# Experts image by image, with the second image's routing and the first image's outputs between the expert tiles

**Profile.** One profiled execution on the slowest core, in us unless ns is written; L12 is line 12 of the kernel. 1 busy time (PEld: TensorE's weight loads), 2 busy tenths in 40 slices (PEclk: granted clock), 3 DMA queues, 4 the chain that ended last, 5 costly groups with the idle time before them and its releaser, 6 DMA issues.

```text
span 2517.8 us, 60421 instructions
## 1 busy us (share of the span) xinstructions
PE 2002.7 (80%) x20124; PEld 1895.6 (75%) x20125; DVE 1633.9 (65%) x4385; ACT 1255.2 (50%) x2704; POOL 1086.1 (43%) x1444
## 2 busy tenths in 40 slices
PE   5998999999799798878788746552599999999343
PEld 5897999998699797877778645452599999999232
DVE  4586665665577566546566546455577788888665
ACT  4675443333477554544445325332377777777122
POOL 3575223222276513343443432567455566566000
PEclk9998999999799898887888875555799999999555
DMA  4332555666333265555666566553566545544899
GB/s 137 108 95 65 172 153 137 176 169 165 109 107 92 71 195 172 170 180 172 193 187 197 163 220 245 184 176 136 165 205 201 180 153 152 156 148 142 312 366 361
DMA packets 334949, 433.67 MB, mean 172 GB/s; under 512 B 87469, under 2 KB 260141, under 8 KB 333805
## 3 DMA queue, kind: packets, MB, share of 16 engines
q1 hardware_dynamic: 260816, 293.58, 39.6%
q0 software_dynamic: 41024, 97.10, 11.0%
q10 hardware_dynamic: 32913, 40.34, 4.8%
HBM read 277.12 MB, written 159.94 MB: 174 GB/s over the span
## 4 chain that ended last, share of the span: by engine, by line
PE 48%; DMA 14%; issue 12%; DVE 7%; ACT 7%; another core or an unknown queue 4%; POOL 4%; SPq 2%; DVEq 2%; POOLq 1%; ACTq 0%
PE ps_y L420 16%; PE ps_a L420 7%; PE ps_o L1030 6%; DMA out<-o_out 6%; PE ps_b L967 4%; PE ps L420 4%; DMA expert_out<-e_out,dest 4%; POOL taps L2212 2%; POOL expert_out L2302 2%; PE ps_tok L861 1%; PE ps_a L905 1%; PE ps_o L1017 1%; PE ps_r L1143 1%; PE ps_k L1054 1%
## 5 line engine op out<-in xcount | busy, mean ns | idle before, releaser
L420 PE MATMUL ps_y<-cat_hi,wp 128*128 128x288 f32 x2048 | 500.3, 319 | 13.2 <-issue 9.7
L2258 POOL DMA_DIRECT2D patches<-rows_scratch x348 | 194.5, 601 | 599.6 <-PE ps_o L1017 399.2
L2302 POOL DMA_INDIRECT expert_out<-e_out,dest x304 | 316.7, 1042 | 238.8 <-issue 130.3
L420 PEld LDWEIGHTS ps_y<-cat_hi,wp 128*128 128x128 f32 x2048 | 366.5, 201 | 18.9 <-issue 17.7
L2212 POOL TENSOR_TENSOR taps<-taps,g_rows 96x108 f32<-96x108 f32 (+3 forms) x440 | 252.6, 600 | 159.9 <-ACT g_rows L1286 156.0
L420 PE MATMUL ps_y<-cat_lo,wp 128*128 128x288 f32 x1024 | 316.0, 309 | 4.6 <-issue 4.4
L1733 DVE SCALAR_TENSOR_TENSOR cat_lo<-ps_o,cat_hi 128x288 fp32r<-128x288 f32 (+1 forms) x576 | 227.6, 419 | 133.2 <-ACT cat_hi L1377 84.2
L1371 ACT ACTIVATE bands<-ps_b 112x288 f16<-112x288 f32 (+4 forms) x256 | 105.0, 410 | 404.2 <-PE ps_b L967 328.1
L1377 ACT ACTIVATE cat_hi<-ps_o 128x288 fp32r<-128x288 f32 (+1 forms) x576 | 213.1, 384 | 137.5 <-remote 70.3
L1725 DVE SCALAR_TENSOR_TENSOR bands<-ps_b,bands 112x288 f16<-112x288 f32 (+4 forms) x256 | 116.4, 455 | 253.5 <-ACT bands L1371 217.9
L420 PE MATMUL ps<-e_hi,w_now 128*128 128x256 f32 x1216 | 241.8, 282 | 0.9 <-issue 0.9
(11 more groups left out here) (241 smaller groups left out, 4768.1 us busy)
## 6 DMA issues: line engine op xcount, KB each, us to landing
e_x<-expert_in SPq DMA_DIRECT2D x152, 260.0 KB
o_y<-expert_out SPq DMA_DIRECT2D x48, 768.0 KB, 6.8
patches<-rows_scratch SPq DMA_DIRECT2D x160, 192.0 KB
patches<-rows_scratch SPq DMA_DIRECT2D x256, 108.0 KB
patches<-rows_scratch SPq DMA_DIRECT2D x192, 112.0 KB
x_in<-in_x SPq DMA_DIRECT2D x48, 384.0 KB, 3.7
rows_scratch<-rows_st SPq DMA_DIRECT2D x48, 384.0 KB, 4.2
y_scratch<-y_acc SPq DMA_DIRECT2D x48, 384.0 KB
```

The costliest lines, as they stand in the source:

```text
L420: mm = eng.matmul(out, lhs[p], rhs[q], start=start and n == 0, stop=stop and n == 2)
L2258: pool.dma_start(patch_target(s, n), patch_source(m, s, n)).then_inc(patch_pooled[s % RING], 16)
L2302: pool.indirect_dma_start(out=ys_dram, out_offset=bass.IndirectOffsetOnAxis(ap=at, axis=0), in_=e_out[:, u, j], in_offset=None).then_inc(e ...
```

**Starting point.**

- median of 3 runs: 2523.69 us
- profiled execution, its own time: 2519.6 us
- its span: 2517.8 us
- TensorE busy: 2002.7 us (80%)
- VectorE busy: 1633.9 us (65%)
- ScalarE busy: 1255.2 us (50%)
- GpSimd busy: 1086.1 us (43%)
- mean granted TensorE clock: 0.853

**Computes.**

```python
x = x + _L0_conv_ref(_ln_c(x), ...)      # ends in relu(group_norm(projection))
t = _to_tokens(x)
t = t + _L0_ffn_ref(_ln_t(t), ...)       # this is _moe(tokens = _ln_t(t)), below
x = _from_tokens(t, x)

logits = tokens @ router_w.T             # 8 experts
rw, re = top_k(softmax(logits), 2)
rw = rw / maximum(rw.sum(-1), 1e-12)
combine = zeros.at[arange(N)[:, None], re].set(rw)
out = tokens
for e in range(E):
    h = gelu(tokens @ w1[e] + b1[e], approximate=False)
    y = h @ w2[e] + b2[e]
    out = out + combine[:, e:e+1] * y
```

**Patch.** The expert regions, tables and tiles become those of one image: twice 80 tiles (`STREAM`) in place of 152. The stages of routing, experts and outputs become one stream without barriers. Between the parts of the first image's tiles every engine does a step of the second image's routing; from the second image's eighth tile on, every third tile has one output group of the first image. Expert weights are split into high and low parts during the first image's convolution, kept in DRAM, and loaded whole when the convolutions have ended. Tile loads have three buffers in place of two, and residuals of 6 groups instead of 28 are loaded early. The loops are unrolled. The core of the diff, first the sizes and schedules:

```diff
-CAP = TOKENS + S
-ETILES = TOKENS * TOP // S + E
+CAP = PIX + S
+ETILES = PIX * TOP // S + E
+STREAM = IMAGES * ETILES
-EARLY = 28
+EARLY = 6
+EX = 3
+GROUPS_OUT = PIX // TC
...
+        SLOTS = RANK_AT + TP * (CPAIRS - 1) + 1
+        expert_ticks = [4 * 3 + (7 * k_ + 1) // 2 for k_ in range(SLOTS)]
+        plans = (Schedule(conv_ticks), Schedule(expert_ticks))
+        OUT_FIRST = ETILES + 7
+        def out_group_at(n):
+            g = (n - OUT_FIRST) // 3
+            return g if n >= OUT_FIRST and (n - OUT_FIRST) % 3 == 0 and g < GROUPS_OUT else None
```

A tick is a quarter of a tile. Then TensorE, ScalarE, VectorE and GpSimd in the stream:

```diff
+            for n in range(STREAM):
+                first_product(n)
+                routing(1, 4 * n)
+                if n + 2 < STREAM:
+                    turn_in(n + 2)
+                routing(1, 4 * n + 1)
+                g = out_group_at(n - 2)
...
+                if g is not None:
+                    turn_out(g)
...
+                if n:
+                    second_product(n - 1)
+                routing(1, 4 * n + 2)
+                routing(1, 4 * n + 3)
+            second_product(STREAM - 1)
+            for g in range(GROUPS_OUT, 2 * GROUPS_OUT):
+                turn_out(g)
...
+            act.wait_ge(proj_done, 4 * IMAGES * STEPS)
+            act.dma_start(w1[:]..., w_dram[0]...).then_inc(w_loaded_1, 16)
+            act.dma_start(w2[:]..., w_dram[1]...).then_inc(w_loaded_2, 16)
...
+            for n in range(STREAM):
+                hidden(n)
+                routing(1, 4 * n)
+                routing(1, 4 * n + 1)
+                if n + 2 < STREAM:
+                    input_hi(n + 2)
+                routing(1, 4 * n + 2)
+                routing(1, 4 * n + 3)
+                g = out_group_at(n - 2)
+                if g is not None:
+                    write_out(g)
...
+            for n in range(STREAM):
+                hidden_lo(n)
+                routing(1, 4 * n)
+                if n + 2 < STREAM:
+                    input_lo(n + 2)
+                routing(1, 4 * n + 1)
+                if n + 2 < STREAM:
+                    weights(n + 2)
+                routing(1, 4 * n + 2)
+                if n:
+                    output(n - 1)
+                routing(1, 4 * n + 3)
+                g = out_group_at(n)
+                if g is not None:
+                    combine(g)
...
+            for n in range(STREAM):
+                send(n)
+                while thirds < 3 * CPAIRS and scatter_after(thirds // 3, thirds % 3) <= n:
+                    scatter_rows(CPAIRS + thirds // 3, thirds % 3)
+                    thirds += 1
```

More of the change, by code:

```diff
@@ L306, in build @@
[L306 to L319, removed]
+            stats = sbuf(r1, "stats", [128, 2, 4, 6])
@@ L334, in build @@
         with ExitStack() as r1:
[L335 to L339, removed]
+            with ExitStack() as r2:
+                ps_t = psum(r2, "ps_t", [128, 2, CC, 512])
+            with ExitStack() as r2:
+                psum(r2, "routing", [128, 512])
+                ps_g = psum(r2, "ps_g", [128, 2, 256])
+            psum(r1, "first_banks", [128, 2, 512])
             ps_x = psum(r1, "ps_x", [128, 2, CC, S])
@@ L731, in _ @@
                         load_patches(s)
+                    if not m:
+                        for i in range(8):
+                            if s == split_step(i) - 3:
+                                load_weights(i)
+                            if s == split_step(i) + 2:
+                                store_weights(i)
+                        if 20 <= s < 20 + 2 * IMAGES * E and s % 2 == 0:
+                            fill_rest((s - 20) // 2)
                     behind = s - UNITS1 - 18
@@ new lines, in _, with fill_ends @@
+            for n in range((STEPS - UNITS1 - 18 + 1) // 2, 18):
+                store_rows_of(n // 6, n % 6)
+            def fill_ends(r):
+                sp.wait_ge(tabled, r * TABLE_ALL + TABLE_ENDS)
+                for e in range(E):
+                    first = r * XBLOCK + e * CAP
+                    end = sp.value_load(region_end[0:1, r, e:e + 1], min_val=first, max_val=first + PIX)
+                    sp.dma_start(xs_dram[ds(end, S)], a["k_fill"][r, e]).then_inc(filled, 16)
+                sp.wait_ge(filled, 16 * E * (IMAGES + r + 1))
+                for u in range(HELD):
+                    sp.wait_ge(r_scattered[u], 16 * TP * TOP * (CPAIRS // HELD) * (r + 1))
+                sp.wait_ge(tabled, (r + 1) * TABLE_ALL)
@@ L825, in _ @@
+            for g in range(sent, 2 * GROUPS_OUT):
+                load_outputs(g)
         @block.tensor
         def _(pe):
[L828 to L829 removed]
             leave(pe)
@@ L1189, in first_product, with second_product @@
                 mm.then_inc(e_first, 1)
-            def expert(n):
-                return pe.value_load(etable[0:1, 0, ds(n, 1)], min_val=0, max_val=E - 1)
-            def second_product(n, u, e):
-                wait(pe, h_lo_done, n + 1)
+            def second_product(n):
+                u = n % 2
+                r, i = divmod(n, ETILES)
+                e = pe.value_load(etable[r][0:1, 0, i:i + 1], min_val=0, max_val=E - 1)
+                pe.wait_ge(h_lo_done, n + 1)
+                after(pe, e_out_done, n - 1)
                 for j in range(S // 128):
@@ new lines, in relu_block, with keep_slot @@
+            def relu_block(j):
+                r = j // BLOCKS
+                act.wait_ge(r_loaded[j % RX], 32 * (j // RX + 1))
+                for c in range(CC):
+                    last = act.activation(r_y[:, j % RY, c], r_y[:, j % RY, c], ACT.Relu,
+                                          bias=gn_bias[:, r, c:c + 1], scale=gn_scale[:, r, c:c + 1])
+                last.then_inc(r_relu, 1)
+            def keep_slot(r, k):
+                p = r * CPAIRS + k // TP
+                if k < ITILES:
+                    act.wait_ge(r_tok, r * ITILES + k + 1)
+                    if r and k == 0:
+                        act.wait_ge(tabled, TABLE_ALL)
+                    if k % TP == 0 and p >= HELD:
+                        act.wait_ge(r_scattered[p % HELD], 16 * TP * TOP * (p // HELD))
+                    last = act.activation(r_ln[:, p % HELD, k % TP, 0:C], ps_k[:, 0:C], ACT.Copy)
+                    if k % TP == TP - 1:
+                        after(act, r_read, p - 1)
+                        last = act.activation(r_raw[:, p % 2], ps_k[:, 256:256 + TP * E], ACT.Copy)
+                ranked = ranked_in(k)
+                if ranked is not None:
+                    q = r * CPAIRS + ranked
+                    act.wait_ge(r_ranked, q + 1)
+                    after(act, r_based, q)
+                    last = act.activation(r_count[:], ps_k[:, 304:304 + (TP + 1) * E], ACT.Copy)
+                if k < ITILES or ranked is not None:
+                    last.then_inc(r_kept, 1)
@@ L1471, in _ @@
-                leave(act)
-            enter(act, 5 * N_ENG)
+                        if m:
+                            routing(0, unit(s) + n)
+                    for i in range(8):
+                        if not m and s == split_step(i):
+                            weights_split(i)
+                if not m:
+                    leave(act)
+            act.wait_ge(proj_done, 4 * IMAGES * STEPS)
+            act.dma_start(w1[:].rearrange("p e z c -> p (e z c)").bitcast(F32), w_dram[0].rearrange("p e z c -> p (e z c)")).then_inc(w_loaded_1, 16)
@@ L1506, in weights_hi @@
-            def weights_hi(k, w):
-                act.wait_ge(w_loaded, 16 * (k + 1))
-                act.activation(w[:, :, 0], w_stage[:], ACT.Copy).then_inc(cw_hi, 1)
-            def step(pair, v):
-                relu(pair + 1, v + 1)
-                norm(pair, v)
-            relu(0, 0)
-            norm(0, 0, False)
-            relu(1, 1)
-            step(1, 1)
-            step(2, 2)
-            with act.Fori(0, CPAIRS // KEPT - 1) as t:
-                for k in range(3, 3 + KEPT):
-                    step(t * KEPT + k, k % KEPT)
@@ L1522, in _ @@
-            for pair in range(CPAIRS - 3, CPAIRS - 1):
-                step(pair, pair % KEPT)
-            weights_hi(0, w1)
-            norm(CPAIRS - 1, (CPAIRS - 1) % KEPT)
-            to_route(CPAIRS - 1, 0)
-            to_route(CPAIRS - 1, 1)
-            weights_hi(1, w2)
-            act.wait_ge(top_dve, 1)
-            for m, (one, two) in enumerate(((gap0, gap_two0), (gap, gap_two))):
-                act.activation(soft[:, m * ITILES:(m + 1) * ITILES], one[:], ACT.Exp)
-                last = act.activation(soft1[:, 0:2, m * ITILES:(m + 1) * ITILES], two[:], ACT.Exp)
@@ L1534, in _ @@
-            last.then_inc(top_exp, 1)
-            leave(act)
-            enter(act, 6 * N_ENG)
-            def input_hi(n, u):
-                wait(act, e_turned, n + 1)
-                act.activation(e_hi[:, u], ps_x[:, u], ACT.Copy).then_inc(e_hi_done, 1)
-            def hidden(n, u):
-                wait(act, e_first, n + 1)
+            act.wait_ge(y_stored, 16 * (24 + 21))
```

(78 more changed lines are left out.)

1374 lines of the change are left out of this document (557 added, 817 removed).

**Estimate beforehand.** GpSimd's queue was expected to pace the first image's tiles, taken at 6.2 us from TensorE's work, busy share and clock. 1520 + 460 + 336 + 100 = 2416, plus some 5 us for seams: 2420 us, between 2365 and 2490.

**After the run.** The kernel now needs 3.7% more time.

The changed kernel takes 2613.47 us (median of 9 runs, 2600.77 to 2622.39) against 2518.53 us in the 10 runs of before beside it: ratio 1.0373 (95% interval 1.0348 to 1.0399). Profiled spans are 2603.5 and 2517.8 us.

What follows compares the result with a forecast made beforehand.

Steps and rivals of the forecast that it cites:

- a tile with routing: First image's expert tiles: up to 4.9 us of TensorE work at full clock, taken as 6.2 us for busy share and clock.
- GpSimd's queue: First image's tiles: expected to set their pace, 2 own scatters and 2.3 of routing at 1.34 us, 5.7 us a tile.
- First output: Start of the expert tiles after the convolutions: tile 0 at 1510 plus 10 us on the convolutions, 1520 in the sum.
- The first image's 80 tiles: Expert tiles of the first image: 66 with routing at 6.2 us and 14 at 3.6, 460 us.
- The second image's: Expert tiles of the second image: 80 at 4.2 us, 336 us.
- The tail: After the last expert tiles: 24 output groups at 3.7 us and a start, 100 us.
- 10 us more for the convolutions: Convolutions ahead of the tiles: 10 us added for the weight splitting and fills.
- short transposes of the output groups on TensorE: Second image's tiles: six transposes of 0.28 us every third tile, giving 4.2 us a tile.
- The rival named in the forecast: First image's mixed tiles wait mutually, TensorE's clock 0.53: 66 tiles take 607 us, total about 2620; slower had chance 0.06.

**Why the prediction was wrong.**

The forecast was 2420 us and faster; measured are 2613.47 us, and a ratio of 1.0373 to the kernel before.

**The main cause.** The second image's routing was not hidden among the first image's expert tiles: they took 7.6 us each instead of 3.5, 302 us more for 73 tiles, against the 282 us of the stage that was removed. With all routing put ahead of the tiles again, everything else as changed, the kernel was faster (ratio 1.025): the same 73 tiles took 273 us instead of 558, and the routing by itself 300, of which 46 are a wait ahead of the tiles that the changed kernel has too. Where the 285 us more in the mixed tiles went, as an estimate from TensorE's busy time: it worked for 376 of the 558 us, and for about 249 of the 273 (209.43 in 230 us of them). So some 127 us are work (the routing's matmuls, and a granted clock of 0.81 in place of 0.98), and some 158 us are time in which TensorE stood.

**The step that failed.** The forecast gave a tile with routing 6.2 us: at most 4.9 us of work for TensorE, and a share for waiting taken from the stage in which routing was already mixed with a convolution; GpSimd's queue, with 5.7 us a tile, was to set the pace. The work was about right: 376 us in 73 tiles are 5.1 us each, at a granted clock of 0.81. The waiting was not: TensorE stood for 2.5 us a tile where the forecast left 1.3. GpSimd's queue set no pace: a scatter cost it 1.31 us, as forecast, but it waited 230.6 us for the tiles' outputs. In 530 us of these tiles TensorE waited 70.6 us for VectorE's residual add, 45.3 us for the load of a tile's rows, and some 48 us for nothing that the profile shows; ScalarE waited 122 us ahead of one of its steps for TensorE's products or their late signals, VectorE 58.1 us for ScalarE. No engine was busy for more than 68% of the time. The engines, each in its own fixed order, waited on one another. The slow stretch was 73 tiles long, too, and not 66.

**The part of the scatters.** GpSimd's indirect scatters (DMAs of 128 rows to addresses from a table) can slow TensorE: 144 of them, put alone among tiles that had no routing, with no other engine waiting for them, cost 195 us (210 by the profiled spans), and 96 put alone into the first image's convolution cost 71 us. Neither can be taken for the price in the changed kernel. Among tiles, TensorE slowed from the seventh scatter of a run on, from 10.1 matmuls per scatter to 2.1, and those runs were mostly of 14; the changed kernel's were mostly of 2, 6 and 8, and TensorE did as much at the end of a run of 8 as at its start (7.8 and 7.5). What does show there are late signals, the semaphore steps that other engines wait for: in 530 us some signal of TensorE was over 2 us late for 83 us, and over 0.2 us late for 107. An estimate from that, if late signals are the only way there: the scatters hold at most about a third of the 302 us. The kernel that would measure it, with routing between the tiles and its scatters left out, was not run.

**The sum, term by term.** First output: a start at 1520 forecast, 1562 measured. The first image's 80 tiles: 460 forecast, 587 measured (1562.4 to 2149.6). The second image's: 336 against 352. The tail: 100 against 101.6, right. So of the 187 us between 2416 and the span of 2603, 127 lie in the first image's tiles and 42 ahead of them.

**The seam and the convolutions.** The forecast allowed 10 us more for the convolutions; they took 40 more. Leaving out the weight split gave back 25 us in the first image's convolution; the 16 us by which the second image's became longer stay unexplained. Tile 0 also has to wait for the last rows, whose store took 28 us beside the load of the weights.

**The second image's tiles.** They were forecast at 4.2 us and took 4.4. The reason given (short transposes of the output groups on TensorE) can at most be a part of it: with a third output buffer they took 3.9 us, and the ratio fell to 1.0217. An output waited for the scatter of two tiles ago to land; that round trip took 9 us, with the output groups' reads now beside it.

**The rival named in the forecast.** It had the tiles wait on one another, with TensorE's clock at 0.53, 9.2 us a tile and about 2620 us. The waiting came out. The clock did not: it was 0.80 there, as good as the 0.82 that the forecast had taken for itself. That its total of 2620 is so near to 2613 is luck: it made the first image's tiles 70 us too long (607 us and 50 for the last 14, against 587), and the late start (42 us) and the second image's tiles (16 us) made up for most of it.

**What fell.** Two waits stood out in the profile: that for the residual add, and that for the load of a tile's rows. Moving the add earlier removed the first and left 555 of 558 us in the tiles with routing; storing the residuals later removed the second and left 574; with both and the third output buffer it was 549. In that last kernel the scatters stood in runs of up to 14, TensorE fell from 9.4 matmuls per scatter to 2.5 after the sixth, and some signal of it was over 2 us late for 218 of 530 us, where it had been 83. One wait had made room for another.

**What stays open.** How the scatters stop TensorE; no run separates the ways. How the 158 us in which TensorE stood divide between late signals and the engines' own order. And what truly single scatters would cost: held back by two they took 537 us in these tiles and 2543.47 us in all (ratio 1.0112), but they still ran in rows of up to 16.

The profile before had a hint. The first image's routing already ran inside the second image's convolution, and that took 587 us against 376 for the first image's, which has none: 211 us more in a stage that holds a routing of the size that takes the second image 282 us by itself (what else differs between the two convolutions was not separated). The forecast took that stage's busy share and clock and not its length. One run of 12 scatters in it, the first two and the other ten, shows TensorE slowing there as well, from 47 matmuls in 2.6 us to 34 in 12.5:

```profile
1118.90:1121.50 2.60, 2.60 (x47) 2.52 (x46) 2.60 (x6) 0.87 (x3) 2.03 (x2) 1.00 0.93 273
1121.50:1134.00 12.50, 6.12 (x34) 4.35 (x30) 2.20 (x8) 1.88 (x4) 9.67 (x10) 0.66 0.63 198
```

(Window and its length in us; busy us and, in brackets, instructions of TensorE's matmuls, its weight loads, VectorE, ScalarE and GpSimd; granted clock, DMA share, GB/s.)

**What to carry to other kernels.**

Before hiding a stage under another, look for a place in the profile where the same work is already mixed in, and take its price from there: the lengthening of the host stage, not the busy time of the engine that gets the work. When several engines in fixed order feed one another, price the waits between them, and not the longest queue alone. When removing the largest wait leaves the pace unchanged, add the suspected cost alone to a clean stage; then check in the trace that it has the same form there (here the length of the runs of scatters) before its price is carried back.

**What the runs showed of the hardware.**

Long runs of indirect scatters from GpSimd slow TensorE, with no other engine in its way, and make its signals late. In the convolution with added scatters it did 86 matmuls in 13 us where 144 had taken 12; the 96 scatters, in runs of 8, cost 0.74 us each on the mean. Among expert tiles 144 of them, in runs of mostly 14, cost about 1.4 us each on the mean, nearly all from the seventh of a run on (2.1 matmuls a scatter, after 10.1). Short runs cost TensorE nothing that shows: with runs of 1 to 3 in the kernel before it was 97% busy, and during the 22 runs of 4 in the second image's tiles it kept its pace (10.9 matmuls a scatter in their first half, 12.1 in the second). With all routing ahead of the tiles, runs of up to 6 made 20 of 159 signals over 2 us late, by at most 4.4 us, and the tiles took 3.7 us.

TensorE's signals (the semaphore steps that other engines wait for) came up to 13.6 us after the modelled end of their matmul with the add, the stores and the third buffer moved together, and up to 15.4 us with the 144 scatters alone (68 of 187 over 2 us late); waits that end with such a signal stand in the profile as "remote". VectorE's and ScalarE's own signals were not late where scatters were added alone. Part of the price passes through the clock: with the 144 scatters alone the mean granted clock fell from 0.98 to 0.74 (between the levels of 1.2 and 2.4 GHz), where TensorE now stands idle between matmuls. Its time in matmuls rose by about 88 us (322 us for 1921 matmuls, against 209 x 1921 / 1721 = 234), the rest is idle time.

The Trainium skill, in "SBUF — State Buffer", section "SBUF: two separate sides", says that engine ports and DMA ports are separate and that a DMA and a computing instruction cannot slow each other. Taken as a rule for the whole chip, this case's traces differ: with indirect scatters added and nothing else, the stage that TensorE works through became 71 us longer in one kernel and 195 us in another. Whether a port or something else is the way, no run here shows.

The landing of an output's scatter took 6.39 us after it was sent (5.5 to 7.7 us in the 20 of them that stand in the chain between 2170 and 2480 us), in a stretch with much other traffic (238 GB/s in 2200 to 2300 us). The Trainium skill's page "DMA: Bandwidth & Descriptors", section "Anatomy of one DMA — SWDGE (gpsimd) path", gives about 2.0 us plus the bytes over 436 GB/s, an estimate of 2.3 us for these 128 KB; the measured time is almost three times that, and it is what made two buffers too few.
